# A four-stage vision tower on Trainium2: another order of stages around the start of causal attention

### What does this kernel compute?

```python
h = tok(x, ...)                    # a: 4x4 patches attend to their pixels, 256 tokens x 64 per image
h = h + linear_attention(layernorm(h))          # b
h = h + ffn_block(layernorm(h))                 # c: causal attention, then d: experts

# b, in batches of 1024 tokens
q, k, v = split(x @ W_qkv + b_qkv)              # q, k centred
q2 = l2_normalize(q*q / (sum(q*q) + 1e-7), axis=-1)
k2 = l2_normalize(k*k / (sum(k*k) + 1e-7), axis=-2)      # over the tokens
attn = v + q2 @ (k2.T @ v) / sqrt(N)
out = attn @ W_out + b_out

# c, in sequences of 256 tokens here: rmsnorm, 4 query heads of 16, 2 key heads, rope
y = softmax(causal(q @ k.T / 4)) @ v;   x = x + y @ wo.T
# d: router (softmax, top 2 of 8), each expert: (silu(f @ w1.T) * (f @ w3.T)) @ w2.T, weighted
```

### Which lines change?

Only the order of the second schedule is changed. After b's step 2 comes c's preparation, ahead of b's step 3. Then the nine parts of b's steps 3, 4 and 5 are dealt out singly between the 24 slots of c's steps -2 and -1: 6 slots, a part, 1 slot, a part, 2 slots, a part (step 3 is done), 3, 2 and 2 slots each followed by a part (step 4), 1, 2 and 2 slots each followed by a part (step 5), and 3 last slots. The numbers of parts are the same, and from c's step 0 on the order is as before.

```diff
--- before.py
+++ after.py
@@ -2252,8 +2252,10 @@
 def second_schedule():
 
     c_slots, d_units = 12, UNITS
-    parts = ["b"] * 3 * (4 - EARLY_GROUPS) + ["c"]
-    parts += ["c"] * c_slots + ["b"] * 3 + ["c"] * c_slots + ["b"] * 3
+    parts = ["b"] * 3 + ["c"]
+    for ahead in (6, 1, 2, 3, 2, 2, 1, 2, 2):
+        parts += ["c"] * ahead + ["b"]
+    parts += ["c"] * 3
     parts += ["c"] * c_slots + ["c", "c"] * 8 + ["c"] * (2 * c_slots - 4 - 6) + ["d"] * d_units + ["c"] * 9
     rest = ["c"] * (3 * c_slots - 3)
     for n in range(6 * d_units):
```

### What did one profiled run look like?

How to read it: one execution, slowest core, us unless ns; L and a number is a source line. 1 busy time by engine, 2 the same in 40 slices (tenths; PEclk the granted TensorE clock), 3 DMA queues, 4 the chain that set the end, 5 groups by cost and what they waited for, 6 DMA issues and landing times. The chain is left out here.

```text
span 592.0 us, 11219 instructions; the slowest of 8 cores (583.6 to 592.0 us)
## 1 busy us (share of the span) xinstructions
PE 494.9 (84%) x4064; PEld 284.6 (48%) x4076; DVE 389.7 (66%) x763; ACT 310.6 (52%) x688; POOL 245.8 (42%) x230
## 2 busy tenths in 40 slices
PE   1797988988889765657899999999296989999997
PEld 0343554455444334553665767667163434444443
DVE  2654888988999786766438486598256775454543
ACT  3676777867754323421436657566357354343442
POOL 0046667567222022241124546443245355655551
PEclk9999999999999797757559999999758999999999
DMA  8960033120000002000200001000930237675510
GB/s 239 343 213 2 1 144 143 21 125 1 3 1 3 0 2 87 1 1 0 75 0 2 2 1 37 2 2 3 198 73 3 45 74 157 135 157 114 120 40 19
DMA packets 17175, 38.29 MB, mean 65 GB/s; under 512 B 6624, under 2 KB 6880, under 8 KB 16096
## 3 DMA queue, kind: packets, MB, share of 16 engines
q1 hardware_dynamic: 17120, 37.57, 23.9%
HBM read 34.29 MB, written 1.18 MB: 60 GB/s over the span
## 5 line engine op out<-in xcount | busy, mean ns | idle before, releaser
L2040 PE MATMUL bank<-h,d_wsb 64*128 64x512 f32 x176 | 88.6, 629 | 8.8 <-DVE d_hidden L2097 6.6
L1998 ACT ACTIVATE d_silu<-bank 128x512 f32<-128x512 f32 x88 | 52.5, 597 | 74.6 <-PE bank L2041 71.6
L1253 POOL TENSOR_TENSOR c_pr<-c_pr,c_rsum 128x512 f32<-128x512 f32 x48 | 50.5, 1055 | 77.4 <-DVE c_rsum L1636 77.4
L1338 ACT ACTIVATE c_pr<-bank,c_mx 128x128 f32<-128x128 f32 (+1 forms) x128 | 52.5, 421 | 53.5 <-DVE c_mx L1629 53.5
L2041 PE MATMUL bank<-d_gate_slots,d_wsb 64*128 64x512 f32 x128 | 66.3, 638 | 0.0
L1629 DVE TENSOR_REDUCE c_mx<-bank 128x2 f32<-128x512 f32 (+1 forms) x48 | 32.8, 685 | 48.4 <-PE bank L1434 36.7
L2097 DVE TENSOR_TENSOR d_more_hidden<-d_silu,bank 128x512 f32<-128x512 f32 x56 | 38.3, 684 | 31.9 <-ACT d_silu L1998 31.6
L630 DVE TENSOR_TENSOR a_prod<-bank,a_q 128x512 f32<-128x512 f32 x64 | 43.7, 684 | 15.5 <-PE bank L534 15.0
L388 ACT ACTIVATE a_wbc<-bank 128x512 f32<-128x512 f32 x64 | 34.6, 593 | 35.6 <-PE bank L556 35.6
L1978 POOL TENSOR_TENSOR d_gate_slots<-h,d_gate_slots 128x512 f32<-128x512 f32 x32 | 41.6, 1313 | 22.9 <-DMA d_gate_slots<-gate_lines 22.9
L2040 PEld LDWEIGHTS bank<-h,d_wsb 64*128 64x128 f32 x176 | 29.8, 190 | 41.7 <-DVE d_hidden L2097 16.5
(11 more groups left out here) (245 smaller groups left out, 1154.2 us busy)
## 6 DMA issues: line engine op xcount, KB each, us to landing
a_x<-in_x SPq DMA_DIRECT2D x4, 2048.0 KB, 12.1
d_gate_slots<-gate_lines SPq DMA_DIRECT2D x16, 512.0 KB, 8.5
a_early<-in_x SPq DMA_DIRECT2D x3, 2048.0 KB, 28.4
d_gate_slots<-gate_lines SPq DMA_DIRECT2D x16, 252.0 KB
a_early<-in_x SPq DMA_DIRECT2D x4, 512.0 KB, 9.9
h<-c_ft SPq DMA_DIRECT2D x16, 128.0 KB, 2.4
d_gate_slots<-gate_lines SPq DMA_DIRECT2D x8, 168.0 KB
d_wsb<-in_wd SPq DMA_DIRECT2D x1, 1056.0 KB, 4.7
```

The source lines that it names most:

```text
L1253: nc.gpsimd.tensor_tensor(p, p, each(RSUM[n % 4][:, 0:segments], 512 // segments), ALU.mult).then_inc(S["probs_ready"], 1)
L1338: last = nc.scalar.activation(PR[n % 4][:, o], pS[n % 3][:, o], ACT.Exp, bias=MX[n % 3][:, b:b + 1], accum_out=SUM[n % 4][:, b:b + 1])
L1998: nc.scalar.activation(SG[k][:], pH1[own(t, n)][:], ACT.Silu).then_inc(S["silu_ready"], 1)
L2040: nc.tensor.matmul(pH1[own(t, n)][:], wsb[gate_rows, cols], F2[u][gate_rows, :], start=True, stop=True)
```

### How fast was the old version?

| what | before |
|---|---|
| median of the timed runs | 593.27 us |
| the profiled execution, its own time | 593.79 us |
| its span on the slowest core (core 6) | 592.0 us |
| spans of the 8 cores | 583.6 to 592.0 us |
| mean granted TensorE clock, core 6 / core 1 | 0.916 / 0.932 |
| TensorE matmul busy | 494.9 us (84%) |
| VectorE, ScalarE, GpSimd busy | 389.7, 310.6, 245.8 us |

### Did it help?

The kernel now needs 1.8% more time.

| what | before | after |
|---|---|---|
| median, runs beside each other | 595.19 us | 605.41 us |
| ratio, 95% interval | | 1.0183 [1.0145, 1.0222] |
| span of the slowest core, profiled execution | 592.0 us (core 6) | 602.9 us (core 7) |
| median of the 8 spans | 589.6 us | 595.6 us |
| from the barrier to the first score maximum, median core | 62.5 us | 68.5 us |

The change made the kernel slower by 1.8%. A few executions of every kernel were slower for another reason, with the cores of one die at a lower clock; ratios, intervals and counts of cores leave them out.

A forecast was written before the change was run, and what follows sets the result against it. The stretch before the first scores was taken as bound by chains hopping between engines in program order; 6.5 us won less 5 us given back left 1.5 us, for 591 us, range 583 to 599.

The forecast's parts named there:

- TensorE is full behind the first scores: From 287.2 us TensorE is busy 19.44 of 19.8 us, so time won before the first scores arrives nearly whole.
- the preparation is only moved: VectorE's weight scaling, which held TensorE idle 4.91 us before step 4, would hold step 3's transposes in the same way.
- A cost of 5 us: Query rotation waits for step 4's fold, norms and outputs, the second also for step 5's key norms: 2.2 + 1.4 + 1.5 us.
- the wait for its key norms: VectorE must read step 5's key norms before rotating the second query; no separate size given.
- A gain of 6.5 us: Before the first scores: at most 4.5 us of idle time filled, plus 2 us of statistics run inside step 3.
- 4.5 us of TensorE's idle time in the chain: In 265 to 280 us, 15 - 10.50 us idle, into which linear attention's steps 4 and 5 fall; at most 4.5 us.
- 2 us of statistics: Statistics now run inside linear attention's step 3, winning a further 2 us.
- 5 - 6.5 = -1.5: Net before the first scores: 5 us given back against 6.5 us won, leaving a gain of 1.5 us.
- The clock, taken as able to go either way by 5 us: Clock granted 0.50 in 287.2 to 307 us; half that stretch would save some 5 us, and changed pauses may shift it either way.
- The way to a slower end that was named: Chains in series add 5 us and half clock lasts 8 us longer, for 606 us; slower by over 2%: chance 0.05.

### Why was the prediction wrong?

The main cause is a chain made longer by order: linear attention's step 4 ends (fold, norms, output products, finish) inside the query projections of causal attention instead of ahead of them, and VectorE has to write step 5's key norms before it rotates the second query. The stretch from the step -1 transposes to the first key projections grew from 8.8 to 14.6 us at about half clock, and the first score maximum came 62.5 to 68.5 us after the barrier on the median core. On the slowest core a second cause is added: TensorE stays at half clock for 27.2 us behind the first scores where the kernel before had 18.4 us at most in its profile, which goes with a rest of the run 4.4 us longer. Its first score maximum came 7.4 us later, and 7.4 + 4.4 less 0.9 us in front of the barrier are the 10.9 us between the slowest spans.

Point by point:

- **That TensorE is full behind the first scores, so that a shift there arrives at the end: right.** From the first maximum to the end the median core took 300.1 us before and 300.6 us after.
- **That the preparation is only moved: right as to the pause, but its cost was put at nothing.** The pause of 4.9 us on TensorE reappeared ahead of step 3. With the preparation moved alone the kernel took 596.9 us, 0.4% over the kernel before; its first score maximum came 4.4 us later in the profiled execution, and its median core ended 1.5 us later over all timed runs.
- **A cost of 5 us for what now stands ahead of the query rotations: right, a little low.** The piece measured 14.6 - 8.8 = 5.8 us more. With step 4's last part put ahead of the transposes, 3.6 us of it went. With step 5 put back whole, 2.0 us went; that is the wait for its key norms, which the forecast named and gave no size. The cost also hangs on the clock: on single cores that passed the piece at a granted clock of 0.92 (before) and 1.00 (changed, pauses filled) it was 10.1 - 6.2 = 3.9 us.
- **A gain of 6.5 us, from 4.5 us of TensorE's idle time in the chain and 2 us of statistics: this is the step that failed.** The idle time was counted as room, but the work put into it is itself a chain across TensorE, ScalarE, VectorE and back, and every engine takes its instructions in order. The room could be used only where the next instruction of both chains was ready at once. What was got back was 0.7 us, from the key projections to the first scores (12.7 to 12.0 us). Step 5 put back whole left the median of the whole stretch the same: 27.9 against 28.2 us from transposes to first maximum. The 2 us of statistics inside step 3, for which no row was given, were not got back either: the transposes started 39.7 to 39.9 us after the barrier on four cores and 41.9 us on the other four, against 38.8 to 40.2 us before. On a pair of cores of the first kind the sum up to the first scores is 5.8 + 0.6 - 0.7 = 5.7 us where 5 - 6.5 = -1.5 was written. On the late-starting cores, the slowest among them, 2.2 us more stand ahead of the transposes; why they start later is open.
- **The clock, taken as able to go either way by 5 us: it went one way.** The time is that of the slowest of eight cores, and a stretch that one core in three or more has is found on at least one of eight nearly always. No core of 208 in runs of the kernel before ended at 598 us or over; 15 of 24 of the changed one did, and 10 of 32 with only steps 4 and 5 dealt out and the preparation left in its place. The way to a slower end that was named, 5 us of chains in series and a half clock 8 us longer for 606 us, is close to what happened (605.41 us, with 6 us at the median core and a half clock 27.2 - 18.4 = 8.8 us longer); it was given too small a chance. The nearness of 606 is in part luck: 591 + 5 + 8 is 604 even if all of the half clock is lost, and the 8.8 us of it that came cost only 4.4. The ratio of 1.8% still lies within the 2% that was forecast, but the time is 6.4 us above the top of the range, 599 us.

How far the clock follows from TensorE's pauses is settled in part. With 26 unused matmuls in the pauses of the changed kernel the clock from barrier to first maximum rose to about 0.8, the time fell from 605.41 to 601.91 us and the share of cores that ended at 598 us or over from 15 of 24 to 10 of 48. The Trainium skill, "TensorE: Matmul & The Clock Gate", section "What's actually happening", says that the throttled state is the default and activity releases it; the higher clock with filled pauses agrees. But two profiled cores with the filled pauses still fell to 0.50 at the first scores and stayed there for 27.2 us with TensorE busy 14.00 of 14.00 us. What decides between 13.6 and 27.2 us was not found (two cores of the changed kernel with the same start and the first maximum within 0.03 us had 16.8 and 27.2 us), so the clock's share is measured and its trigger is open. No run here moved the start of the scores without changing the pauses.

### What carries over to other kernels?

Idle time inside a dependent chain is not free room for another dependent chain when all engines run in program order: before dealing one stage's parts between another's, walk each inserted part through every queue and ask which instruction of the host chain now waits for its last link. Put a part where its engine would idle and its inputs have long been there, as the outputs of step 4 ahead of the transposes, which gave 3.4 us back there. When the time is that of the slowest of many cores, look at the set of cores, not at one: a slow stretch that only some cores have sets the time as soon as one core has it in every run. And where the time hangs on one core of eight, a gain of 3.4 us on every core can show as 1.7 us.

### What did the runs show of the hardware that was not expected?

- TensorE spent 12.8 us at the granted clock of 0.50 on the median core of the kernel before, counted from the mean clock of the 40 us behind the first score maximum, and 27.2 us on some cores of the dealt kernels, under a load of 14.00 of 14.00 us. The values found again and again were 7.2, 10.4, 13.6 and 27.2 us; 13.6 us of half clock more went with a rest of the run that was some 6 to 7 us longer (300 against 307 us).
- Extra matmuls in its pauses made the same engine quicker at the useful work: the median core of the kernel before, filled, ended at 586.5 us against 589.4 us of the same kernel unfilled and timed beside it, though the slowest core and so the time did not change clearly.
- Small VectorE operations on 128x8 took 0.94 to 1.01 us beside a GpSimd operation of 1.04 to 1.26 us, and two of the three took 0.17 us without it.
